# Feed-forward of a four-layer kernel: transposes two steps and second projection three steps behind the gate products

### What is the reference?

```python
def _L0_ffn_ref(x, router_scale, router_w, gating_w, linear_w, per_expert_scale):
    ...
    probs = jax.nn.softmax(logits, axis=-1)
    _, top_k_idx = jax.lax.top_k(logits, K)          # K = 2 of 8 experts
    ...
    gate0 = jnp.einsum('bld,ehd->bleh', x, gating_w[:, 0])   # 128 -> 256
    gate1 = jnp.einsum('bld,ehd->bleh', x, gating_w[:, 1])   # 128 -> 256
    act = jax.nn.gelu(gate0) * gate1
    out = jnp.einsum('bleh,ehd,ble->bld', act, linear_w, combine)   # 256 -> 128
    return out.astype(x.dtype)
x = x + _L0_attn_a_ref(_layernorm(x, axis=-1), ...)
x = x + _L0_ffn_ref(_layernorm(x, axis=-1), ...)
x = x + _L0_attn_b_ref(_layernorm(x, axis=-1), ...)
x = x + _L0_ffn_ref(_layernorm(x, axis=-1), ...)
```

### Which lines change?

In each feed-forward stage the transposes of the product come two steps behind the gate products in place of one, and the second projection three steps in place of two; the stage has one more step. VectorE's product waits for the transposes two steps back, and the copy of a quad's rows moves from odd to even steps.

```diff
@@ vector, ff_product
                 dve.wait_ge(m["gel_done"], p + 1)
+                if p >= 2:
+                    dve.wait_ge(m["acts_ps"], p - 1)
@@ vector, feed_forward
-                for s in range(n + 2):
+                for s in range(n + 3):
...
-                    if s >= 3 and s % 2:
-                        ff_rows(q0 + (s - 3) // 2)
+                    if s >= 4 and s % 2 == 0:
+                        ff_rows(q0 + (s - 4) // 2)
@@ scalar, feed_forward
-                for s in range(n + 2):
+                for s in range(n + 3):
...
-                    if 1 <= s <= n:
-                        ff_acts(2 * q0 + s - 1)
+                    if 2 <= s < n + 2:
+                        ff_acts(2 * q0 + s - 2)
@@ tensor, feed_forward
-                for s in range(n + 2):
+                for s in range(n + 3):
...
-                    if 1 <= s <= n:
-                        ff_acts(p - 1)
-                    if s >= 2:
-                        ff_down(p - 2, experts[p - 2])
+                    if 2 <= s < n + 2:
+                        ff_acts(p - 2)
+                    if s >= 3:
+                        ff_down(p - 3, experts[p - 3])
```

### What did one profiled run look like?

How to read it: one execution, slowest core, us unless ns; L and a number is a source line. 1 busy time by engine, 2 the same in 40 slices (tenths; PEclk the granted TensorE clock), 3 DMA queues, 4 the chain that set the end, 5 groups by cost and what they waited for, 6 DMA issues and landing times.

```text
span 1129.8 us, 16581 instructions
## 1 busy us (share of the span) xinstructions
PE 939.7 (83%) x4978; PEld 600.5 (53%) x4978; DVE 727.0 (64%) x1856; ACT 608.7 (54%) x1073; POOL 569.0 (50%) x679
## 2 busy tenths in 40 slices
PE   4666665589799899999999999989999997999960
PEld 2333343378688555554545455445555444888750
DVE  3766777746355677787777877776767753554552
ACT  4655554445344266666666666656666664544420
POOL 2466665227255464654857748437284412125365
PEclk9766667689899799999999999999999998999995
DMA  8970000014243000000000000001000000234352
GB/s 317 403 285 17 17 17 13 25 47 132 73 115 94 19 18 3 19 1 19 20 1 27 12 19 19 2 1 47 1 19 1 20 1 29 76 102 122 103 147 71
DMA packets 76148, 69.89 MB, mean 62 GB/s; under 512 B 8864, under 2 KB 61472, under 8 KB 75680
## 3 DMA queue, kind: packets, MB, share of 16 engines
q1 hardware_dynamic: 67008, 51.44, 14.0%
q0 software_dynamic: 8192, 16.79, 4.9%
q10 hardware_dynamic: 864, 0.60, 0.2%
HBM read 26.86 MB, written 41.94 MB: 61 GB/s over the span
## 4 chain that ended last, share of the span: by engine, by line
PE 48%; POOL 21%; DVE 13%; issue 9%; SPq 3%; DMA 3%; ACT 2%; POOLq 0%; DVEq 0%; ACTq 0%
PE banks L1493 9%; PE banks L1526 8%; POOL xs L1082 8%; PE banks L1512 6%; PE banks L1439 3%; PE banks L1291 2%; DVE mpad_odd L662 2%; DMA xin<-xs 2%; PE banks L1234 2%; PE banks L1413 2%; PE banks L1415 2%; PE banks L1414 2%; POOL ybuf L1099 2%; POOL room L1171 2%; PE banks L1425 2%
## 5 line engine op out<-in xcount | busy, mean ns | idle before, releaser
L937 ACT ACTIVATE wstage<-banks 128x1024 f32<-128x1024 f32 x256 | 261.9, 1025 | 172.4 <-PE banks L1512 168.5
L1493 PE MATMUL banks<-room 128*128 128x512 f32 x512 | 231.9, 457 | 20.8 <-DVE mpad_odd L662 13.2
L1512 PE MATMUL banks<-qpm,room 128*128 128x512 f32 x512 | 201.3, 398 | 0.0
L662 DVE TENSOR_REDUCE mpad_even<-banks 128x1 fp32r<-128x512 f32 x256 | 164.5, 684 | 50.0 <-PE banks L1493 46.8
L1171 POOL TENSOR_TENSOR room<-krow,cols 128x512 fp32r<-128x512 f32 x128 | 129.7, 1045 | 128.1 <-ACT krow L927 128.1
L662 DVE TENSOR_REDUCE mpad_odd<-banks 128x1 fp32r<-128x512 f32 x256 | 164.6, 683 | 37.2 <-PE banks L1493 34.2
L1099 POOL DMA_INDIRECT ybuf<-ys,yslots x128 | 121.9, 952 | 104.7 <-DMA ys<-yrow 51.1
L1493 PEld LDWEIGHTS banks<-room 128*128 128x128 f32 x512 | 99.0, 194 | 114.8 <-DVE mpad_odd L662 44.1
L1082 POOL DMA_INDIRECT xs<-xn_ff,slots x112 | 110.1, 983 | 73.9 <-issue 56.4
L1526 PE MATMUL banks<-wstage 128*32 128x512 f32 x1024 | 136.4, 605 | 4.3 <-ACT wstage L937 4.3
L631 DVE TENSOR_TENSOR prod<-banks,gel 128x512 f32<-128x512 f32 x84 | 57.9, 689 | 97.6 <-ACT gel L900 96.9
(11 more groups left out here) (184 smaller groups left out, 1592.4 us busy)
## 6 DMA issues: line engine op xcount, KB each, us to landing
xs<-yrow SPq DMA_DIRECT2D x9, 2048.0 KB, 13.9
xin<-xs SPq DMA_DIRECT2D x168, 64.0 KB
ys<-yrow SPq DMA_DIRECT2D x42, 256.0 KB
res<-in_x SPq DMA_DIRECT2D x8, 256.0 KB, 5.9
wstage<-in_wgate SPq DMA_DIRECT2D x1, 2048.0 KB, 9.9
ybuf<-ys,yslots POOLq DMA_INDIRECT x128
out<-res SPq DMA_DIRECT2D x8, 256.0 KB, 3.3
xs<-xn_ff,slots POOLq DMA_INDIRECT x112, 2.2
```

Source lines behind the costliest of these rows:

```text
L662: dve.tensor_reduce(mpad[group % 2][:, at % T, hh, ONE:ONE + 1], bank[hh % 2][:, :], AX.X, ALU.max, negate=True).then_inc(m["sc_max"], 1)
L937: act_e.activation(eb[:, n % EBUFS, :], banks[:, two:two + 2, :].rearrange("p a s -> p (a s)"), ACT.Exp, scale=SCALE_B).then_inc(m["st_exp ...
L1493: pe.matmul(bank[hh % 2][:, :], qp[:, g, t * P:(t + 1) * P], kp[:, hh, g, :], start=True, stop=True).then_inc(m["sc_ps"], 1)
L1512: last = pe.matmul(bank[KEY_BANKS[pair] + hh % 2][:, :], kp[:, hh, g, t * P:(t + 1) * P], qpm[:, g % 2, :], start=True, stop=True)
```

### How long did it take before?

| | before |
|---|---|
| median of 3 runs | 1132.72 us (1125.35 to 1134.34) |
| profiled execution, its own time | 1131.56 us |
| profiled execution, span of the core | 1129.8 us |
| PE busy | 939.7 us (83%) |
| DVE busy | 727.0 us (64%) |
| ACT busy | 608.7 us (54%) |
| POOL busy | 569.0 us (50%) |
| mean granted TensorE clock | 0.910 |

### Faster or slower?

The kernel now needs 13.8% more time.

The changed kernel takes 1286.88 us (median of 4 runs, 1285.77 to 1291.73), the kernel before 1132.95 us in the same set; the ratio is 1.1383, with a 95% interval of 1.1324 to 1.1441. It is slower by 154 us, where 97 us were forecast.

What follows compares the result with a forecast made beforehand. The prediction took the feed-forward load loop, already about as fast as TensorE, as the bound. 105 us, less some 8 and about 15 us, plus 15 us, gave about +97 us: 1230 us, range 1190 to 1272 us.

Steps and rivals of the forecast that it cites:

- 34 quads times 3.1 us: Feed-forward stages: the 16 and 18 quads not loaded first in a stage each pay 3.1 us more, 105 us.
- 15 us for lost clock: Even steps of the feed-forward stages: idle TensorE runs at a lower clock, an estimated 15 us added.
- the load loop had no slack: Feed-forward stages: loads already run about as fast as TensorE; it waits 4.7 us in 8 waits over the second stage.
- The loop's new form: A feed-forward quad becomes the even step plus 6.17 us from yrow copy to column transposes: 9.5 us for 6.37.
- The even step at 3.32 us: Feed-forward loop: column transposes to the end of the even step's projection, 1014.19 to 1017.51, take 3.32 us.
- 15 us off the tail: End of the run: GpSimd does more gathers before a slower TensorE ends, which takes off about 15 us.
- 8 us off: First stage, around 285 to 300 us: TensorE already idled before the second group's tokens, so some 8 us come off.

### Why the direction was right and the size wrong

The main cause is SyncE's in-order queue. Each quad's loads are issued behind the store of a quad four places back, and the change makes that store's rows a step later while the loads are still wanted at the same step. (A quad is four blocks of 128 rows and takes two steps; its even step begins with the column transposes, which read the loads.) TensorE waited 116.5 us for loads in place of 13.2 us, and the idle time took its clock down (0.870 on average against 0.910, and 0.923 with matmuls put into that time), which made the same matmuls 58.5 us longer. With the loads moved ahead of one store and the changed steps kept, the kernel took 1114.57 us in place of 1286.88 us; with the old steps and only the store held back a step, it took 1245.62 us against 1128.47 us before.

The forecast was 34 quads times 3.1 us, 105 us, less 8 us and 15 us that would be hidden elsewhere, plus 15 us for lost clock: 97 us. Measured were 154 us. The 8 us and both 15 us were the author's estimates; no row gives them. The first window of the earlier trace rows has 5.04 us of idle TensorE (15.00 less 9.96), and what the other two came to is told below.

- **That the load loop had no slack: right.** TensorE's waits of 4.7 us in 8 places of the second stage told that the loads already ran about as fast as TensorE. Moving them to an earlier place took 0.8% off the old order too (1120.65 us against 1128.47 us, ratio 0.9916, interval 0.989 to 0.9942).
- **The loop's new form: right.** It was forecast as the even step plus 6.17 us from the copy of the rows to the next column transposes. The chain of waits after shows just these links, and 6.16 us for the second part in one quad. All 34 quads that were counted wait, that is all but the first four of each stage.
- **The even step at 3.32 us, with a lump of 15 us for lost clock: this failed.** The step was read where the clock was 1.00, and the lump was not worked out for the loop that the change makes. That loop leaves TensorE idle about 3.4 us in every quad, and the second stage was then granted 0.82. The even step took 5.4 us there on average (4.69 to 6.23 us in 17 quads), and a quad 11.61 us, not 9.5 us. With matmuls put into the idle time the clock was 1.00, the even step 3.4 us and a quad 9.75 us on average. That kernel took 103 us more than the kernel before (1231.45 us against 1128.47 us) in place of 154 us, so the clock is worth some 51 us, not 15.
- **15 us off the tail, because GpSimd would have gathered more rows by the time a slower TensorE ends: also wrong, by 12 us.** TensorE's last work ended 36.7 us before the end of the span before (1093.1 of 1129.8 us) and 33.8 us after (1251.1 of 1284.9 us): 3 us. GpSimd's gathers wait for VectorE's combines (the last four such waits of the run after were 6.30 to 28.75 us), and those are placed at fixed steps of the stage, so they slow down with it.
- **8 us off for the time that TensorE already idled in the first stage, before the tokens of its second group of sequences: near.** The one wait there before was 5.04 us. The three quads around it (275.91 to 305.27 us) took 29.4 us, some 10 us more than three quads of the second stage at 6.49 us; in the run after, the same three took 36.5 us, 1.7 us more than three at 11.61 us. So some 8 us were hidden there.

With the mis-sized terms put right the sum closes. From the first to the last column transposes of a stage it took, in us:

| | first stage | second stage |
|---|---|---|
| before | 130.6 | 132.0 |
| after, with matmuls in the idle time | 171.7 | 190.1 |
| after | 194.3 | 221.8 |

With the idle time filled the loop alone cost 41 and 58 us, 99 us in all, where 105 less 8 us were forecast for it; in that, two small misses partly cancel: 3.26 us a quad in place of 3.1 us (111 us for 34), and some 12 us in place of 8 for quads that were already slower before, nearly all in the first stage and those three among them. The lower clock added 23 and 32 us, some 54 us by this count and 51 us by the medians. Behind the last column transposes TensorE took 3.7 us more, in a stage that has one step more, and the tail was 3 us shorter: 154 us.

The traces show where the clock was lost: behind 30 of the 34 waits for loads in the run after the gate products are 0.43 us apart, and 0.23 us in the odd step that follows. Behind the other four, the first three and the last of the first stage, they were 0.23 us apart.

### What carries over to other kernels?

Before a stage is deepened, follow every semaphore that it makes later to all its waiters, those in DMA queues too: what else stands behind a store in its engine's queue, and when is that wanted? Here a loop that already waited a little on loads (13.2 us in 14 waits) had no step to give: 116.5 us in 34 waits after. When the new loop is longer than TensorE's work in it, price that work at the lower clock for the part that follows the idle time (here 5.4 us for an even step that took 3.4 us with the idle time filled), from rows at that clock, and not by a lump; and look at what holds back the engine that is to catch up in the tail.

Look also at what a load could be issued ahead of: with the loads issued one place earlier in the queue, one wait for loads, of 6.5 us, was left of 34 with 116.5 us.

### What did the runs show that was not expected?

- Adding 408 matmuls whose result nobody uses made the changed kernel faster by some 55 us (1231.45 us in place of 1286.88 us, in separate sets whose kernels before differ by 4.5 us). With waits of at most 1.6 us before the column transposes the clock of the second stage was 1.00; with waits of 3.4 us a quad on average, and nothing else in them, it was 0.82.
- The four loads of a quad, whose row numbers are read from a table, took 2.81 us of SyncE's queue in the earlier trace rows and 2.81 to 3.46 us in the second stage after; in the quad of the chain above it was 3.06 us, half of the 6.16 us from the copy of the rows to the use of the loaded ones. The four readings of a row number (L293) are 0.26 to 0.56 us each in that chain, 1.37 us together.
